# Second normalisation and row split moved into the expert stage of a gated cross-attention and mixture-of-experts kernel

**Profile.** One profiled execution on the slowest core, in us unless ns is written; L12 is line 12 of the kernel. 1 busy time (PEld: TensorE's weight loads), 2 busy tenths in 40 slices (PEclk: granted clock), 3 DMA queues, 4 the chain that ended last, 5 costly groups with the idle time before them and its releaser, 6 DMA issues.

```text
span 417.4 us, 10937 instructions
## 1 busy us (share of the span) xinstructions
PE 348.1 (83%) x3185; PEld 263.6 (63%) x3186; DVE 310.6 (74%) x730; ACT 197.4 (47%) x391; POOL 199.1 (48%) x238
## 2 busy tenths in 40 slices
PE   0689969869668733979999999999999999999970
PEld 0567757658546531367777777777777776767740
DVE  2899999999999769869666666666666665656650
ACT  2789788798897721255333333333333222424320
POOL 1666556575656400442555555555555445544331
PEclk9999985585695855599999999999999999999995
DMA  7735557455564410021333332332223224232311
GB/s 253 256 110 175 185 162 240 156 184 179 187 213 150 142 38 6 26 54 28 53 45 47 51 44 45 51 51 45 47 48 53 39 33 55 45 45 32 41 19 19
DMA packets 30429, 38.17 MB, mean 91 GB/s; under 512 B 5216, under 2 KB 26848, under 8 KB 30272
## 3 DMA queue, kind: packets, MB, share of 16 engines
q1 hardware_dynamic: 22912, 27.41, 20.5%
q0 software_dynamic: 7488, 10.39, 16.1%
HBM read 28.28 MB, written 9.50 MB: 91 GB/s over the span
## 4 chain that ended last, share of the span: by engine, by line
PE 51%; DVE 26%; issue 7%; ACT 7%; DMA 4%; POOL 2%; DVEq 1%; SPq 1%; POOLq 1%; ACTq 0%
PE bank L1084 25%; PE bank L1109 23%; DVE weights L699 5%; DVE x2n L710 3%; DVE kq L680 2%; ACT weights L555 2%; PE bank L1069 2%; DMA seq_in<-normed_rows,gather_now 2%; DVE raw L853 2%; ACT masked L562 1%; DVE x2split L716 1%; DVE seq_in L687 1%; DVE rotary L670 1%; DVE rotary L667 1%; DVE rotary L657 1%
## 5 line engine op out<-in xcount | busy, mean ns | idle before, releaser
L616 ACT ACTIVATE raw<-bank,b1c 128x256 f32<-128x256 f32 (+1 forms) x192 | 73.1, 431 | 148.5 <-PE bank L1084 146.9
L1084 PE MATMUL bank<-rotary,weights 128*128 128x256 bf16 (+1 forms) x1152 | 114.2, 253 | 3.1 <-DVE rotary L888 2.4
L1084 PEld LDWEIGHTS bank<-rotary,weights 128*128 x1152 | 98.6, 98 | 18.9 <-issue 4.7
L536 POOL DMA_INDIRECT out_rows<-context,scatter_now x39 | 62.7, 1608 | 82.3 <-DVE context L929 76.1
L501 POOL DMA_INDIRECT seq_in<-normed_rows,gather_now x39 | 45.4, 1163 | 26.7 <-POOL gather_now L493 21.1
L1109 PE MATMUL bank<-weights,kq 128*128 x320 | 54.0, 326 | 0.1
L919 DVE TENSOR_TENSOR context<-bank,raw 128x256 f32<-128x256 f32 x39 | 15.2, 421 | 51.4 <-PE bank L1109 51.4
L474 POOL TENSOR_SCALAR_AFFINE_SELECT masked<-masked 128x512 f32<-128x512 f32 x48 | 40.2, 866 | 26.3 <-ACT masked L562 26.2
L1109 PE MATMUL bank<-weights,masked 128*128 x304 | 51.4, 326 | 0.0
L961 PE MATMUL bank<-cstb,kq 128*128 128x128 bf16 x256 | 30.2, 300 | 25.1 <-DVE kq L680 12.8
L961 PEld LDWEIGHTS bank<-cstb,kq 128*128 128x128 bf16 x256 | 26.0, 139 | 27.7 <-issue 26.3
(11 more groups left out here) (118 smaller groups left out, 484.2 us busy)
## 6 DMA issues: line engine op xcount, KB each, us to landing
weights<-w_in SPq DMA_DIRECT2D x16, 1024.0 KB, 5.7
seq_in<-x_in SPq DMA_DIRECT2D x16, 128.0 KB, 2.2
context<-ctx_in SPq DMA_DIRECT2D x16, 128.0 KB, 2.1
out_rows<-seq_in SPq DMA_DIRECT2D x16, 128.0 KB, 1.7
normed_rows<-x2split SPq DMA_DIRECT2D x16, 128.0 KB, 1.8
raw<-b_in_ SPq DMA_DIRECT2D x1, 1024.0 KB, 9.2
cst<-const_in_ SPq DMA_DIRECT2D x1, 736.5 KB, 4.4
seq_in<-normed_rows,gather_now POOLq DMA_INDIRECT x39, 3.0
```

The source lines that it names most:

```text
L536: pool.indirect_dma_start(out=out, out_offset=bass.IndirectOffsetOnAxis(ap=scatter_now[tile[2]][:, half:half + 1], axis=0), in_=yout[side] ...
L616: last = nc.scalar.activation(act32[:, c * ROWS:c * ROWS + n], h_ps[pair][:, c % 2 * ROWS:c % 2 * ROWS + n], ACT.Gelu, bias=b1c[:, bass.ds ...
L1084: last = nc.tensor.matmul(h_ps[c // 2][:, c % 2 * ROWS:c % 2 * ROWS + rows], weights[:, bass.ds(e * (8 * CHUNK) + d * 2 * CHUNK + c // 2 * ...
```

**Timings so far.**

| what | value |
|---|---|
| measured time, median of 3 | 421.64 us |
| profiled execution: its own time, its span | 419.24 us, 417.4 us |
| PE, DVE, ACT, POOL busy, share of the span | 83%, 74%, 47%, 48% |
| chain that ended last | PE 51%, DVE 26%, issue 7%, ACT 7%, DMA 4% |
| the expert matmuls L1084, L1109 in that chain | 25%, 23% |
| DVE `x2n` L710, DVE `x2split` L716 in that chain | 3%, 1% |
| gathers L501: number, median from issue to landing | 39, 3.0 us |
| the eight bf16 transposes L1069 of a wide tile, at 191.76 us in the chain | 0.45 us |

**Task.**

```python
# x: (16, 128, 256) float32, ctx: the same shape; 16 heads of 16; 8 experts, hidden 1024, top 2
x = x + tanh(g_xattn[0]) * xattn(layernorm(x), ctx, ctx)
x = x + tanh(g_ffn[0]) * ffn(layernorm(x), router_w, w1, b1, w2, b2)

def xattn(Q, K, V):      # retention: rotary positions, no softmax
    q, k = xpos(split(Q)), xpos(split(K), downscale=True)
    scores = einsum('bhsd,bhtd->bhst', q, k) * decay_mask     # causal
    return einsum('bhst,bhtd->bhsd', scores, split(V))

def ffn(x, router_w, w1, b1, w2, b2):
    probs = softmax(x @ router_w)
    weights, idx = top_k(probs, 2); weights = weights / weights.sum()
    dispatch = sum(one_hot(idx, 8) * weights)
    h = gelu(x @ w1[e] + b1[e])                                # every expert e
    return sum_e dispatch[e] * (h @ w2[e] + b2[e])

def layernorm(x): return (x - mean(x)) / sqrt(var(x) + 1e-5)
```

**Change tried.** The loop over the sequences no longer computes, splits and stores the normalised rows. It stores x1 twice (to the output and to a row table in DRAM) and keeps mean and variance beside; the router transposes x1 itself and uses router weights from which the mean over the 256 inputs was taken away, so that the mean of a row drops out, and the inverse root scales the difference of the two best logits afterwards. In the expert stage the gathered float32 rows are normalised by VectorE, transposed in float32 by TensorE, and split into high (ScalarE) and low (VectorE) parts on the way out of PSUM. The diff, cut to its core:

```diff
             def step(i, n):
-                if real(i, n - 2):
-                    if real(i, n + 2):
-                        sp.wait_ge(x2n_ok, num(i, n - 1))
-                        sp.wait_ge(x1_out[n % 2], 16 * half_num(i, n))
-                        load_seq(i, n + 2)
-                    sp.wait_ge(x2lo_ok, num(i, n - 1))
-                    sp.dma_start(normed_dram[bass.ds(num(i, n - 2) * P, P), 0:D],
-                                 x2split[(n - 2) % SLOTS][:, :].bitcast(F32)).then_inc(x2_out[n % 2], 16)
+                if real(i, n - 2) and real(i, n + 2):
+                    sp.wait_ge(stats2_ok, num(i, n - 1))
+                    sp.wait_ge(x2T_made, num(i, n - 1))
+                    sp.wait_ge(x1_out[n % 2], 16 * half_num(i, n))
+                    sp.wait_ge(rows_out[n % 2], 16 * half_num(i, n))
+                    load_seq(i, n + 2)
                 if real(i, n - 1):
...
                     sp.wait_ge(x1_ok, num(i, n))
-                    sp.dma_start(out[bass.ds(num(i, n - 1) * P, P), :],
-                                 xin[(n - 1) % SLOTS]).then_inc(x1_out[(n - 1) % 2], 16)
+                    rows = bass.ds(num(i, n - 1) * P, P)
+                    sp.dma_start(out[rows, :], xin[(n - 1) % SLOTS]).then_inc(x1_out[(n - 1) % 2], 16)
+                    sp.dma_start(rows_dram[rows, 0:D], xin[(n - 1) % SLOTS]).then_inc(rows_out[(n - 1) % 2], 16)
                     if real(i, n + 1):
...
             sp.wait_ge(dispatch_ok, 1)
-            sp.dma_start(normed_dram[:, D:D + E].rearrange("(b p) d -> p b d", p=P),
-                         dispatch[:, :, :]).then_inc(dispatch_out, 16)
+            sp.dma_start(rows_dram[:, D:ROW].rearrange("(b p) d -> p b d", p=P),
+                         beside[:, :, :]).then_inc(dispatch_out, 16)
             sp.wait_ge(scattered[0], 16 * ((UNITS_RUN + 1) // 2))
...
             pool.memset(single_ends[:, :], 0.0).then_inc(edges_set, 1)
+            pool.memset(outT[:, 0:P], 1.0 / D).then_inc(ones_set, 1)
             pool.wait_ge(half_set, 1)
...
                         select(i, n, j)
-                if real(i, n + 2) or real(i, n - 1):
-                    inverse_roots(i, n)
                 if real(i, n + 2):
...
                                        ALU.subtract).then_inc(k_ok, 1)
+                    inverse_root(i, n + 2)
+                if real(i, n - 1):
+                    own(pool, mean2_ok, num(i, n))
+                    pool.tensor_copy(beside[:, bass.ds(num(i, n - 1), 1), E:E + 2],
+                                     moments2[:, :].unsqueeze(1)).then_inc(kept, 1)
             over_sequences(step)(pool)
+            pool.wait_ge(kept, B)
+            pool.tensor_scalar(veps2[:, :], rstd2, EPS, None, ALU.add).then_inc(veps2_ok, 1)
+            pool.wait_ge(veps2_ok, 1)
+            pool.tensor_tensor(rstd2, veps2[:, :], minus_half[:, :], ALU.pow).then_inc(rstd2_ok, 1)
...
             gather(shift(start, 1))
-            pool.wait_ge(gate_ok, 1)
+            pool.wait_ge(rowsT_made, 1)
             gather(shift(start, 2))
...
                 if tile_exists(shift(tile, 3)):
-                    pool.wait_ge(gate_ok, tile[0] + 2)
+                    pool.wait_ge(rowsT_made, tile[0] + 2)
                     gather(shift(tile, 3))
...
                         nc.scalar.copy(smask[j], sc_ps[j][:, :]).then_inc(copied, 1)
-                if real(i, n - 2):
-                    act.wait_ge(x2T_made, num(i, n - 1))
-                    nc.scalar.copy(x2T[:, :, :], r_ps[:, 0:D]).then_inc(x2T_ok, 1)
                 if real(i, n + 1):
...
                     nc.scalar.copy(qT[:, :, :], qT_ps[:, 0:8 * P]).then_inc(qT_ok, 1)
+                if real(i, n - 1):
+                    act.wait_ge(x2T_made, num(i, n))
+                    nc.scalar.copy(x2T[:, :, :], r_ps[:, 0:D]).then_inc(x2T_ok, 1)
                 if real(i, n):
...
                     nc.scalar.copy(outT[:, :], outT_ps[:, :]).then_inc(outT_ok, 1)
-                if real(i, n - 1):
-                    act.wait_ge(x2n_ok, num(i, n))
-                    nc.scalar.copy(x2split[(n - 1) % SLOTS][:, 0:D], x2n[:, :]).then_inc(x2hi_ok, 1)
                 if real(i, n + 2):
...
             act.wait_ge(experts_ok, 1)
+            def rows_high(tile):
+                t, k, par, one = tile
+                n = P if one else ROWS
+                act.wait_ge(rowsT_made, t + 1)
+                nc.scalar.copy(rowsT[par][:, 0, :, 0:n], t_ps[:, :, 0:n]).then_inc(rowsThi_ok, 1)
+            rows_high((0, 0, 0, False))
...
                     last.then_inc(gelu_ok, 1)
+                if tile_exists(shift(tile, 1)):
+                    rows_high(shift(tile, 1))
                 if isinstance(t, int) and t < 2:
...
             dve.wait_ge(table_ok, 1)
+            dve.wait_ge(rw_mean_made, 1)
+            nc.vector.tensor_tensor(rw_centred[:, :, :], rw[:, :, :],
+                                    logit_ps.unsqueeze(1).to_broadcast([P, DC, E]),
+                                    ALU.subtract).then_inc(rw_centred_ok, 1)
...
                 nc.vector.tensor_copy(logits[:, bass.ds(num(i, n) * E, E)], logit_ps).then_inc(logit_ok, 1)
-            def normalise_second(i, n):
-                dve.wait_ge(rstd_ok, num(i, n + 4))
-                if real(i, n - 1):
-                    dve.wait_ge(x2T_made, num(i, n))
-                nc.vector.tensor_scalar(x2n[:, :], xin[n % SLOTS], mean2[:, 0:1],
-                                        rstd[:, (n + 3) % SLOTS, 1:2],
-                                        ALU.subtract, ALU.mult).then_inc(x2n_ok, 1)
-            def low_second(i, n):
-                dve.wait_ge(x2hi_ok, num(i, n + 1))
-                nc.vector.tensor_tensor(x2split[n % SLOTS][:, D:2 * D], x2n[:, :], x2split[n % SLOTS][:, 0:D],
-                                        ALU.subtract).then_inc(x2lo_ok, 1)
...
                     rotary_q(i, n + 2)
-                if real(i, n - 1):
-                    normalise_second(i, n - 1)
                 if real(i, n):
...
                         split_low(q)
-                if real(i, n - 1):
-                    low_second(i, n - 1)
                 if real(i, n + 2):
...
                         in1=logits[:, :], op0=ALU.mult, op1=ALU.add))
-            nc.vector.tensor_tensor(gap[:, :], best[:, 1, :], best[:, 0, :], ALU.subtract).then_inc(gap_ok, 1)
+            then(nc.vector.tensor_tensor(gap[:, :], best[:, 1, :], best[:, 0, :], ALU.subtract))
+            dve.wait_ge(rstd2_ok, 1)
+            nc.vector.tensor_tensor(gap[:, :], gap[:, :], rstd2, ALU.mult).then_inc(gap_ok, 1)
             nc.vector.memset(chosen[:, B, :], 0.0).then_inc(chosen_ok, 1)
...
                                          weight[:, :].unsqueeze(2).to_broadcast([P, PICKS, E]), ALU.mult))
-            nc.vector.tensor_tensor(dispatch[:, :, :], weighted[:, 0, :, :], weighted[:, 1, :, :],
+            nc.vector.tensor_tensor(beside[:, :, 0:E], weighted[:, 0, :, :], weighted[:, 1, :, :],
                                     ALU.add).then_inc(dispatch_ok, 1)
...
-            def rows_transposed(tile):
+            def normalise_rows(tile):
+                t, k, par, one = tile
+                e = dve.value_load(tile_expert[0:1, bass.ds(t, 1)], min_val=0, max_val=E - 1)
+                units = parts(tile)
+                dve.wait_ge(gathered[par], 16 * units_of_parity_through(tile))
+                nc.vector.tensor_copy(slot_gate[:, bass.ds(units[0][0], len(units))].unsqueeze(2),
+                                      rows_in[par][:, 0:len(units), bass.ds(e + D, 1)]).then_inc(gate_ok, 1)
+                for half in range(len(units)):
+                    nc.vector.tensor_scalar(rows_in[par][:, half, 0:D], rows_in[par][:, half, 0:D],
+                                            rows_in[par][:, half, D + E:D + E + 1],
+                                            rows_in[par][:, half, D + E + 1:D + E + 2],
+                                            ALU.subtract, ALU.mult).then_inc(rowsn_ok, 1)
+            def rows_low(tile):
                 t, k, par, one = tile
                 n = P if one else ROWS
-                e = dve.value_load(tile_expert[0:1, bass.ds(t, 1)], min_val=0, max_val=E - 1)
-                units = parts(tile)
-                dve.wait_ge(rowsT_made, t + 1)
-                nc.vector.tensor_copy(slot_gate[:, bass.ds(units[0][0], len(units))].unsqueeze(2),
-                                      rows_raw[par][:, 0:len(units), bass.ds(e + D, 1)]
-                                      ).then_inc(gate_ok, 1)
-                nc.vector.tensor_copy(rowsT[par].rearrange("p s c n -> p (s c) n")[:, :, 0:n],
-                                      t_ps[:, 0:4 * ROWS].rearrange("p (s n) -> p s n", s=4)[:, :, 0:n]
-                                      ).then_inc(rowsT_ok, 1)
+                dve.wait_ge(rowsThi_ok, t + 1)
+                nc.vector.tensor_tensor(rowsT[par][:, 1, :, 0:n], t_ps[:, :, 0:n], rowsT[par][:, 0, :, 0:n],
```

(97 more changed lines are left out.)

**Outcome.** The edit cost 16.8% of the run time.

The changed kernel takes 491.43 us (median of 4 runs, 490.18 to 491.54) against 421.52 us: ratio 1.1675, 95% interval 1.1651 to 1.17. It is slower by 70 us, far outside the range forecast.

A forecast was written before the change was run, and what follows sets the result against it. VectorE was taken to bound the attention stage and TensorE the expert stage. The terms -13 - 2 + 1 + 2 + 25 made +13 us, so 434.5 us, range 415 to 446.

The forecast's parts named there:

- a ring of waits in the expert stage: Expert stage: weighing waits for a gather queued behind the scatter that weighing releases; +25 us.
- the attention stage: Loop over sequences: VectorE relief -13 us, no router wait after the last sequence -2, centring router weights +1.
- The turn of a wide tile: Expert stage: a turn takes 12.8 us instead of 10.9; eleven turns at +1.9 us.
- The single tiles: Expert stage: five turns of single tiles at +1.8 us each, 8.9 against 7.1 us.
- The slack: Expert stage: 4 us taken off the cost of the eleven wide-tile turns.
- the shorter end: After the last sequence: router no longer waits for statistics, root and `x2n`; -2 us.
- the longer start: Ahead of the first sequence: centring router weights adds two small matmuls and a subtraction; +1 us.
- The relief itself: Attention stage: VectorE loses `x2n` and the low part, 26.7 us over 16 sequences; half taken, -13 us.
- Half of 26.7 us: Attention stage: only half of VectorE's removed work comes back, as TensorE and ScalarE are also busy; -13 us.
- the float32 transposes: Expert stage, TensorE: nothing new to pay; four in float32 took 0.65 us, eight bf16 ones 0.45.
- The longer way to the first hidden layer: Expert stage, first tile: normalise, then high, then low before it can start; +2 us.
- The strongest rival: Expert stage: gathers three tiles ahead hide the cycle; 396 us, or 410 with half the relief; faster had chance 0.18.

The follow-up runs named there:

- both orders turned round: Changed kernel with weighing put ahead of normalising and the logits copy ahead of the residual on VectorE, all work kept: 422.05 us, ratio 1.0021 to the kernel before.

**Why the prediction was wrong.**

The direction was right, slower; the size was off by a factor of five (+13 forecast, +70 measured), in two steps: a ring of waits in the expert stage, forecast at +25 us and +53.3 in the trace, and the attention stage, forecast at -14 us and +11.7. The ring is the main cause of the slowdown.

**The main cause, which was named and priced too low.** Forecast: VectorE now waits for the gather of tile t+2 before it weighs tile t-1, while GpSimd issues the next gather only behind the scatter which that weighing releases; a ring, worth +25 us (its own parts make 26). Shown: with weighing put ahead of normalising and all work kept, the kernel fell from 491.4 to 440.3 us, and the same wait alone, put into the kernel before, cost 52.9 us. So the ring costs 51 to 53 us, three quarters of the loss. One turn of the changed kernel reads 2.6 us from the weighing to the first scatter, 2.3 to the second, 4.3 to the second gather, 3.0 to its landing and 1.3 to the next weighing: 13.5 us, where TensorE alone needed 10.9. What was mis-sized in the term:

- The turn of a wide tile: 12.8 us forecast, 13.4 measured (ten turns from 231.19 to 364.87 us: 133.7 us, 108.9 before, so +24.8 against +21 for eleven). In one turn compared the part up to the second gather grew from 8.67 to 9.23 us, mainly because the issues of its two scatters took 2.03 and 1.76 us instead of 1.62 and 1.60; why they did was not tried.
- The turns that were not counted: four in which two scatters still stand ahead of the gather of a single tile. They were taken to cost nothing, and took 48.8 us (364.87 to 413.70) against 36.1 before: +12.7 us.
- The single tiles: 9.2 to 10.2 us for each of the next five turns, 48.5 together against 36.0 before: +12.5 against +9.
- The slack: 4 us were taken off for gathers three tiles ahead. It was not there: the first turn took 14.9 us instead of 10.9, +3.9.

With -0.6 in the last three turns the weighings lost 53.3 us where 25 were forecast.

**The step that failed outright: the attention stage.** Forecast: VectorE is the bound, it loses 26.7 us of work, half comes back, with the shorter end and the longer start -14 us. Measured: +11.7. The forecast weighed engines by busy time and did not follow the new order between them. The router's transposes moved one sequence forward on TensorE, and got a wait for the copy of the previous logits, since both live in one PSUM bank; that copy stayed in the middle of VectorE's step. So TensorE stops in each step until VectorE is half through it, 26.2 us in all ahead of these transposes (0.9 before), and VectorE's next residual comes behind TensorE's work in turn. A stretch of the timeline of the changed kernel shows it:

```profile
47.27 0.15 DVE L722 COPY logits<-bank 128x8 f32 x1
...
47.56 0.66 PE L1031 MATMUL bank<-cst,seq_in 128*128 128x128 f32 x2 [2.19 <-DVE logits L722]
...
48.16 1.94 PE L1011 MATMUL bank<-masked,context 128*32 128x128 f32 x32
...
51.94 1.12 PE L1021 MATMUL bank<-cst,outT 128*128 128x128 f32 x4
...
53.09 0.48 DVE L705 SCALAR_TENSOR_TENSOR seq_in<-bank,rstd,seq_in 128x256 f32<-128x256 f32 x1 [0.41 <-PE bank L1021]
```

In the next step the way back goes over ScalarE, which copies the transposed x1 before it makes the high part of a weight chunk; VectorE's low part waits for that. The chain of waits of the changed kernel:

```profile
56.40 0.09 DVE logits L722
...
56.62 0.43 PE bank L1031 x2
57.08 0.04 ACT x2T L572
...
57.42 1.05 ACT weights L557
...
58.77 1.22 DVE weights L717
```

With the copy of the logits moved to the head of VectorE's step, and nothing else, routing began 17.5 us earlier and the kernel took 18.6 us less.

**The relief itself.** With both orders turned round, so that only work differs, the attention stage ends at 143.09 us against 150.68: -7.6, about half of the -14 forecast. "Half of 26.7 us" still took the mean of 1.09 us for the normalising at its word. Where GpSimd was idle, in the last three steps of the kernel before, the same instruction took 0.41 us; in the other thirteen it ran beside GpSimd's subtraction and took 1.25 us. The difference is waiting, and it goes to whichever instruction now stands there. The rotary addition L676, called L693 in the kernel with both orders, doubled without a change of its own; first before, then that kernel (tables by line):

```profile
L676 DVE TENSOR_TENSOR rotary<-rotary 128x256 f32<-128x256 f32 x16 | 7.8, 487 | 0.6
```

```profile
L693 DVE TENSOR_TENSOR rotary<-rotary 128x256 f32<-128x256 f32 x16 | 15.2, 949 | 0.6
```

That is 7.4 us handed back on one line. The whole account of the engines, from 20 us to the routing, again first before, then with both orders turned round (the length, then busy us of PE, PEld, DVE, ACT and POOL):

```profile
20.00:150.00 130.00, 104.09 (x1131) 83.99 (x1123) 124.23 (x256) 105.25 (x174) 74.14 (x93) 0.76 0.53 169
```

```profile
20.00:143.00 123.00, 98.63 (x1139) 76.34 (x1136) 112.70 (x228) 101.67 (x159) 81.90 (x108) 0.70 0.58 180
```

VectorE's busy time fell by 11.5 us and not by 26.7, so other instructions took 15.2 us of it back; and its idle time grew from 5.8 to 10.3 us, in part for loads of ctx (2.7 us) and for high parts of weights (3.8 us). The division is read from two traces. Leaving the two instructions out of the kernel before was to isolate it and did not (429.2 us, as VectorE then waited 14.6 us for loads).

**Smaller terms.** In the wide tiles the float32 transposes cost nothing, as forecast: 141.23 against 141.36 us once both orders are turned. The stretch behind them, mostly single tiles, came out 2 to 4 us longer. The longer way to the first hidden layer was 1.5 us, forecast 2. Not forecast: +5.3 us up to the first weighing, of which 2.6 are the first hidden layer (8.04 us instead of 5.43), 1.7 the second (7.09 instead of 5.42) and 1.1 the idle time between them (2.47 us instead of 1.38). Before, TensorE idled 0.27 us ahead of the first transposes, and the granted clock was 1.00 (2.4 GHz) from 179 to 185 us; after, it idled 2.89 us there and was granted 0.63 from 192 to 200 us, part of the time 1.2 and part 2.4 GHz. In the kernel with both orders turned round and twice as many matmuls run for nothing ahead of the first gathered rows, the first layer took 5.43 us instead of 6.81, and the kernel gained nothing, as that layer then began 2.1 us later.

**The strongest rival**, that the lead of three tiles hides the ring, is refuted: one wait alone in the kernel before costs 52.9 us.

**What to carry to other kernels.**

When work moves to another stage, draw the waits of one step as a graph over all engines, program order on each engine included, and look for a ring that closes once per step; a buffer fetched three tiles ahead does not help if the engine that waits for it must still release the thing behind which the next fetch is queued. Put the instruction that others wait for ahead of the one that itself waits, or that nobody needs soon: the weighing ahead of the wait for a gather, the copy of the logits ahead of the residual. These two swaps were worth 69.4 us of 491 here with no work removed. Price a removed instruction by what it takes alone, not by its mean, when its neighbour on another engine explains the difference; here 15 of 26.7 us came back on other instructions.

**What the runs showed of the hardware.**

- A VectorE instruction that starts just behind an elementwise instruction of GpSimd is held up. Behind GpSimd's subtraction of 128x512 (float32 in, bf16 out) the rotary addition of 128x256, with two inputs, took 1.34 to 1.42 us instead of 0.42, and the normalising of 128x256, with one input and two columns of scalars, 1.25 us instead of 0.41. Beside GpSimd's select (the causal mask) the subtraction `x2split`, with two inputs, took 0.86 us instead of 0.41, while the statistics, with one, kept 0.43; the statistics never stood beside the subtraction. Started first, VectorE kept its time: the rotary addition at 29.34 us, 0.12 us ahead of GpSimd's subtraction, took 0.43 us, and `x2split` at 140.58 us, 0.05 us ahead of the select, 0.42. So the delay follows the place in time and not the instruction: the rotary addition took 487 ns on average in one order and 949 ns in another, and the weights line (the low part of a weight chunk) 1212, 1359 or 1776 ns.
- The Trainium skill, GPSIMD Engine Reference, Specifications, says that GpSimd shares SBUF interfaces with VectorE and contends with instructions that have two SBUF inputs or run in a 2-port perf mode. The rows of two inputs agree, and so do the statistics; the normalising has one input, and which mode it ran in no run here shows.
- Four float32 transposes of 128x128 took 0.44 us in the chain of waits and eight bf16 ones 0.45, both at a granted clock of 1.00: to transpose a float32 tile whole cost no more than to transpose its two bf16 halves.
- From the start of its last scatter to the start of the second gather behind it GpSimd took 4.15 us in the kernel before and 4.30 in the changed one, of which the copy of two indices (0.75 and 0.73 us) and the idle time behind it (0.94 and 0.93) are 1.7 us; in two other kernels that copy took 1.02 and 1.22 us and the whole 4.61 and 4.80. In a ring this counts in full; it did not matter before.
